# Feed-forwards: weights, row statistics and output bias taken in the output projection ahead of them

## The diff under test

The weights of a feed-forward move into an object, `FfnWeights`, that is made before the output projection and is handed to it. The projection's stage fetches the weights and the bias, and from tile 6 on makes one piece of a high part (ScalarE) and from tile 7 on one piece of a low part (VectorE) after each tile's own work. In the two plain feed-forwards the projection also takes each tile's row statistics on VectorE (`bn_stats`), and GpSimd, which copied the rows into the second accumulator, adds the output bias to them on the way. The feed-forward stage keeps no weight work; a plain one makes the means and roots of all 16 tiles in one chain, and has no bias add left. The loops of `out_project` over the tiles on ScalarE and VectorE are written out, for its other callers too. In the shifted feed-forwards the turned rows lie in the memory of the attention's output instead of a tile of their own.

```diff
+class FfnWeights:
+    def __init__(self, sb, w1, w2, b2row):
...
+        half = self.full // 2
+        self.pieces = [(self.w1s, self.w1h, self.w1l, slice(0, P), c) for c in range(KD)]
+        self.pieces += [(self.w2s, self.w2h, self.w2l, slice(0, P), c) for c in (slice(0, half), slice(half, self.full))]
+        if self.rest:
+            self.pieces.append((self.w2s, self.w2h, self.w2l, slice(0, self.rest), self.full))
+
+    def fetch(self, sp, bias_fetched, fetched):
+        sp.dma_start(self.b2s[:, :], self.b2row.to_broadcast([P, D])).then_inc(bias_fetched, 16)
+        sp.dma_start(self.w1s[:, :, :], self.w1.rearrange("(c p) f -> p c f", p=P)).then_inc(fetched, 16)
+        sp.dma_start(self.w2s[:, 0:self.full, :],
+                     self.w2[0:self.full * P, :].rearrange("(c p) f -> p c f", p=P)).then_inc(fetched, 16)
+        if self.rest:
+            sp.dma_start(self.w2s[0:self.rest, self.full, :], self.w2[self.full * P:, :]).then_inc(fetched, 16)
+
+    def high(self, act, t, fetched, made):
+        n = t - 6
+        if n == 0:
+            act.wait_ge(fetched, after(16 * (2 + (self.rest > 0))))
+        if 0 <= n < len(self.pieces):
+            raw, high, _, p, c = self.pieces[n]
+            act.activation(high[p, c, :], raw[p, c, :], ACT.Copy).then_inc(made, 1)
+
+    def low(self, dve, t, made):
+        n = t - 7
+        if 0 <= n < len(self.pieces):
+            raw, high, low, p, c = self.pieces[n]
+            dve.wait_ge(made, after(n + 1))
+            low_part(dve, low[p, c, :], raw[p, c, :], high[p, c, :])
...
 def ffn
...
-                act.wait_ge(w1_loaded, after(16))
-                act.activation(w1h[:, :, :], w1s[:, :, :], ACT.Copy).then_inc(w_high, 1)
...
-                act.wait_ge(w2_loaded, after(w2_all))
-                for p, c in w2_places:
-                    act.activation(w2h[p, c, :], w2s[p, c, :], ACT.Copy).then_inc(w_high, 1)
...
-                        dve.wait_ge(bias_added, after(t + 1 if acc is src else T))
+                        if acc is src:
+                            dve.wait_ge(bias_added, after(t + 1))
...
-                    first_group(dve, norm_step, xn, src, norm, turned, normed, split_w1)
+                    row_norms(dve, step, src, norm, 0, T, counted=True)
+                normalise(0)
+                split_x(0)
...
-                for n, (p, c) in enumerate(w2_places):
-                    pool.wait_ge(w_high, after(n + 2))
-                    low_part(pool, w2l[p, c, :], w2s[p, c, :], w2h[p, c, :]).then_inc(w2_split, 1)
-
-                with pool.Fori(0, T) as t:
-                    if acc is src:
+                if acc is src:
+                    with pool.Fori(0, T) as t:
                         pool.wait_ge(normed, after(t + 1))
-                    pool.tensor_tensor(acc[:, t, :], acc[:, t, :], b2s[:, :], ALU.add).then_inc(bias_added, 1)
+                        pool.tensor_tensor(acc[:, t, :], acc[:, t, :], b2s[:, :], ALU.add).then_inc(bias_added, 1)
...
 def out_project
...
+                if ahead is not None:
+                    ahead.fetch(sp, bias_fetched, fetched)
+                    sp.wait_ge(bias_fetched, after(16))
...
             def _(pool):
+                if also is not None:
+                    pool.wait_ge(bias_fetched, after(16))
                 with pool.Fori(0, T // 2) as i:
...
                         if also is not None:
-                            pool.tensor_copy(also[:, t, :], add_to[:, t, :]).then_inc(kept, 1)
+                            pool.tensor_tensor(also[:, t, :], add_to[:, t, :], ahead.b2s[:, :], ALU.add).then_inc(kept, 1)
...
             def _(act):
-                with act.Fori(0, T // 2) as i:
-                    for u in range(2):
...
+                for t in range(T):
...
+                    act.activation(OT[:, t % 2, :], k.ps[:, t % 2, 0:NB * P], ACT.Copy).then_inc(copied, 1)
+                    if ahead is not None:
+                        ahead.high(act, t, fetched, high_made)
...
             def _(dve):
...
                             half_stats(dve, halves, add_to, t - 1, stats_done)
+                        ahead.low(dve, t, high_made)
...
-                with dve.Fori(0, T // 2) as i:
-                    for u in range(2):
...
+                for t in range(T):
...
+                    dve.tensor_tensor(add_to[:, t, :], k.ps[:, 2 + t % 2, 0:D], add_to[:, t, :], ALU.add).then_inc(y_added, 1)
+                    if ahead is not None:
+                        ahead.low(dve, t, high_made)
+                    if also is not None:
+                        dve.wait_ge(y_added, after(t + 1))
+                        dve.tensor_tensor(also[:, t, :], also[:, t, :], add_to[:, t, :], ALU.add)
+                        dve.bn_stats(norm[:, 0:6, t], add_to[:, t, :])
...
 def out_project_turned
...
                 sp.dma_start(bs[:, :], brow.to_broadcast([P, D])).then_inc(b_loaded, 16)
+                ahead.fetch(sp, bias_fetched, fetched)
                 sp.dma_start(*meanwhile).then_inc(moved, 16)
...
+                pool.wait_ge(bias_fetched, after(16))
                 for t in range(T):
-                    pool.tensor_copy(also[:, t, :], add_to[:, t, :]).then_inc(kept, 1)
+                    pool.tensor_tensor(also[:, t, :], add_to[:, t, :], ahead.b2s[:, :], ALU.add).then_inc(kept, 1)
+
+            @block.scalar
+            def _(act):
+                for t in range(T):
+                    act.wait_ge(y_ready, after(t + 1))
+                    ahead.high(act, t, fetched, high_made)
...
                     dve.tensor_tensor(add_to[:, t, :], k.ps[:, t % 4, 0:D], add_to[:, t, :], ALU.add).then_inc(y_added, 1)
+                    ahead.low(dve, t, high_made)
                     dve.wait_ge(y_added, after(t + 1))
                     dve.tensor_tensor(also[:, t, :], also[:, t, :], add_to[:, t, :], ALU.add)
+                    dve.bn_stats(norm[:, 0:6, t], add_to[:, t, :])
```

More of the change, by code:

```diff
@@ L163, in rstd_of, with row_norms @@
     return norm[:, 7, bass.ds(t, 1)]
-def row_norms(dve, step, src, norm, first, n):
+def row_norms(dve, step, src, norm, first, n, counted=False):
     tmp = norm[:, :, first:first + n]
@@ L172, in row_norms @@
     before = step.n
-    for u in range(n):
-        ins = dve.bn_stats(stats[:, :, u], src[:, first + u, :])
-    step(ins)
+    if not counted:
+        for u in range(n):
+            ins = dve.bn_stats(stats[:, :, u], src[:, first + u, :])
+        step(ins)
     dve.tensor_tensor(mean, stats[:, 1, :], stats[:, 4, :], ALU.add)
@@ L190, in row_norms @@
         step(dve.scalar_tensor_tensor(out=rstd, in0=nw, scalar=1.5, in1=rstd, op0=ALU.add, op1=ALU.mult))
-    assert step.n - before == NORM_STEPS
+    assert step.n - before == NORM_STEPS - counted
 def normalise_group(dve, g, xn, src, norm, turned, normed):
@@ L368, in window @@
     return t // TB * SPAN + t % TB * P
-def ffn(nc, k, src, acc, w1, w2, gain, b1, b2row, glu=False, meanwhile=None, halves=None):
-    F = w2.shape[0]
+class FfnWeights:
+    def __init__(self, sb, w1, w2, b2row):
+        self.w1, self.w2, self.b2row, F = w1, w2, b2row, w2.shape[0]
+        self.full, self.rest = F // P, F % P
+        NB = self.full + (self.rest > 0)
+        self.w1s, self.w1h, self.w1l = (sb(n, [P, KD, w1.shape[1]], t)
+                                        for n, t in (("w1s", F32), ("w1h", F32R), ("w1l", F32R)))
+        self.w2s, self.w2h, self.w2l = (sb(n, [P, NB, D], t) for n, t in (("w2s", F32), ("w2h", F32R), ("w2l", F32R)))
+        self.b2s = sb("b2s", [P, D])
+        half = self.full // 2
[23 more added lines that the diff above has]
+            low_part(dve, low[p, c, :], raw[p, c, :], high[p, c, :])
@@ L374, in ffn @@
+def ffn(nc, k, src, acc, weights, gain, b1, norm, glu=False, meanwhile=None, halves=None, room=None):
+    F = weights.w2.shape[0]
     blocks = [(f, min(P, F - f)) for f in range(0, F, P)]
     NB = len(blocks)
-    full = F // P
-    rest = F - full * P
     RING = 4
+    w1h, w1l, w2h, w2l, b2s = weights.w1h, weights.w1l, weights.w2h, weights.w2l, weights.b2s
     with ExitStack() as held:
         sb = tiles(nc, held)
-        w1s, w1h, w1l = (sb(n, [P, KD, w1.shape[1]], t) for n, t in (("w1s", F32), ("w1h", F32R), ("w1l", F32R)))
-        w2s, w2h, w2l = (sb(n, [P, NB, D], t) for n, t in (("w2s", F32), ("w2h", F32R), ("w2l", F32R)))
-        b2s = sb("b2s", [P, D])
@@ L385, in ffn @@
         shifted = halves is not None
         xn = sb("xn", [P, GT, D])
-        xT = sb("xT", [P, KD, BATCH * SPAN] if shifted else [P, KD, GN])
+        if shifted:
+            xT = room[:, 0:KD * BATCH * SPAN].rearrange("p (c n) -> p c n", c=KD)
+        else:
+            xT = sb("xT", [P, KD, GN])
         edge = sb("edge", [P, 2, 2, KD, T]) if shifted else None
@@ L394, in ffn @@
         gl = sb("gl", [P, 2, GN]) if glu else None
-        norm = sb("norm", [P, 5, 2, T] if shifted else [P, 11, T])
+        if shifted:
+            norm = sb("norm", [P, 5, 2, T])
```

(95 more changed lines are left out.)

## The program it belongs to

```python
def _mha(x, y, ..., causal):
    ...
    x_out = x + o @ li1_w + li1_b
    h = jax.nn.gelu(_ln(x_out, ln3_g, ln3_b) @ li2_w + li2_b, approximate=False)   # 256 -> 1024
    return x_out + h @ li3_w + li3_b                                               # 1024 -> 256
x = x + _mha(x, x, a1..., causal=True)
x = _ln(x, ln2_g, ln2_b)
return x + _mha(x, ee, a2..., causal=False)

def _layer(x, wqkv, qs, ksc, wo, lg, lb, w1, b1, w2, b2):
    ...
    x = x + o @ wo
    h = shift_token(x)
    mu = h.mean(-1, keepdims=True)
    var = h.var(-1, keepdims=True)
    h = (h - mu) / jnp.sqrt(var + 1e-05) * lg + lb
    h = h @ w1 + b1                                 # 256 -> 2 * 682
    a, g = jnp.split(h, 2, axis=-1)
    h = a * jax.nn.gelu(g, approximate=False)
    return x + h @ w2 + b2                          # 682 -> 256
```

## Baseline

| What | Number |
|---|---|
| time, median of 3 runs (lowest to highest) | 3547.64 us (3547.48 to 3556.53) |
| the profiled execution's own time | 3545.5 us |
| its span | 3543.7 us |
| mean granted TensorE clock, share of full speed | 0.864 |
| busy: TensorE / VectorE / ScalarE / GpSimd | 2668.4 / 2131.1 / 1254.0 / 719.5 us |
| output projection of the first feed-forward (stretch read) | 967.0 to 1007.6 us |
| first feed-forward: stage begins, first product | 1007.61, 1018.70 us |
| low part of the first weight there (VectorE, 2048 columns) | 2.29 us |
| low part of the second weight there (GpSimd, 2048 columns) | 4.92 us |
| first feed-forward, 1032 to 1045 us: TensorE, VectorE busy | 5.18, 12.13 of 13.00 us |
| second feed-forward: stage begins, first product | 1376.54, 1387.87 us |
| last feed-forward (shifted): stage begins | 3008.34 us |

### Its profile

How to read it: one execution, slowest core, us unless ns; L and a number is a source line. 1 busy time by engine, 2 the same in 40 slices (tenths; PEclk the granted TensorE clock), 3 DMA queues, 4 the chain that set the end, 5 groups by cost and what they waited for, 6 DMA issues and landing times. The chain is left out here.

```text
span 3543.7 us, 50031 instructions
## 1 busy us (share of the span) xinstructions
PE 2668.4 (75%) x16058; PEld 2072.1 (58%) x16078; DVE 2131.1 (60%) x4233; ACT 1254.0 (35%) x2611; POOL 719.5 (20%) x969
## 2 busy tenths in 40 slices
PE   6985878888777696835886496799798798876363
PEld 4853445555466385835886284488673597655363
DVE  4657268888765577424765575944557643653364
ACT  1411267887722142202222052444214453211231
POOL 1011022222310003024222202211102211100543
PEclk8987989999989798957998698999899899885677
DMA  1011032222110001024221101000000000100432
GB/s 32 5 53 63 2 93 58 68 69 67 39 47 3 12 0 33 0 92 140 85 77 41 36 1 60 1 12 7 26 1 18 1 1 16 40 6 24 138 115 67
DMA packets 77234, 146.23 MB, mean 41 GB/s; under 512 B 13969, under 2 KB 46730, under 8 KB 75658
## 3 DMA queue, kind: packets, MB, share of 16 engines
q1 hardware_dynamic: 72457, 131.51, 12.2%
q0 software_dynamic: 4608, 12.59, 1.1%
HBM read 83.18 MB, written 27.26 MB: 31 GB/s over the span
## 5 line engine op out<-in xcount | busy, mean ns | idle before, releaser
L1365 DVE TENSOR_REDUCE neg<-ps 128x1 f32<-128x1024 f32 x256 | 313.0, 1223 | 102.2 <-PE ps L1256 95.9
L299 PE MATMUL ps<-w2h,hh 128*128 128x256 f32 x896 | 271.6, 303 | 90.9 <-DVE hl L293 64.0
L299 PE MATMUL ps<-xh,w1h 128*128 128x512 f32 (+2 forms) x704 | 259.1, 368 | 83.5 <-ACT hw L2657 28.7
L1317 ACT ACTIVATE x_rows<-ps,neg 128x1024 f32<-128x1024 f32 x256 | 285.9, 1117 | 41.0 <-DVE neg L1365 39.2
L300 PE MATMUL ps<-w2l,hh 128*128 128x256 f32 x896 | 261.7, 292 | 0.0
L301 PE MATMUL ps<-w2h,hl 128*128 128x256 f32 x896 | 261.2, 291 | 0.0
L300 PE MATMUL ps<-xl,w1h 128*128 128x512 f32 (+2 forms) x704 | 252.6, 359 | 0.0
L301 PE MATMUL ps<-xh,w1l 128*128 128x512 f32 (+2 forms) x704 | 251.0, 357 | 0.0
L299 PEld LDWEIGHTS ps<-w2h,hh 128*128 128x128 f32 x896 | 180.7, 202 | 105.1 <-issue 97.6
L1256 PE MATMUL ps<-kst,qst 128*128 128x512 f32 x512 | 192.4, 458 | 52.1 <-ACT x_rows L1317 27.4
L293 DVE TENSOR_TENSOR hl<-hw,hh 128x320 fp32r<-128x320 f32 (+3 forms) x304 | 223.0, 734 | 10.4
(11 more groups left out here) (354 smaller groups left out, 6168.9 us busy)
## 6 DMA issues: line engine op xcount, KB each, us to landing
qst<-q_high SPq DMA_DIRECT2D x128, 64.0 KB, 2.0
qst<-QT SPq DMA_DIRECT2D x128, 64.0 KB, 2.0
kst<-x_rows SPq DMA_DIRECT2D x64, 128.0 KB, 2.4
kst<-KT SPq DMA_DIRECT2D x64, 128.0 KB, 2.4
w1s<-in_L_ffn_c_fc SPq DMA_DIRECT2D x8, 1024.0 KB, 6.2
w2s<-in_L_ffn_c_proj SPq DMA_DIRECT2D x8, 1024.0 KB, 8.6
w1s<-in_L_ffn_w SPq DMA_DIRECT2D x8, 1024.0 KB, 6.8
w2s<-in_L_ffn_w SPq DMA_DIRECT2D x8, 1024.0 KB, 9.3
```

The costliest lines, as they stand in the source:

```text
L299: pe.matmul(out, lh, rh, start=start, stop=False)
L1317: act.activation(pr[:, n % 3, :], k.ps[:, 2 * (n % 2):2 * (n % 2) + 2, :].rearrange("p a n -> p (a n)"), ACT.Exp, bias=neg[:, n % 2:n % 2 ...
L1365: dve.tensor_reduce(neg[:, n % 2:n % 2 + 1], k.ps[:, 2 * (n % 2):2 * (n % 2) + 2, :], AX.XY, ALU.max, negate=True).then_inc(max_done, 1)
```

## Forecast, written ahead of the run

The prediction took VectorE to bound the plain feed-forwards' first group, with TensorE nearly full in the shifted ones afterwards. Its terms, -28 - 7 + 16 + 2 = -17 us, gave 3531 us, range 3517 to 3544.

## Measured

Run time went down by 0.85%.

The kernel after takes 3518.34 us (median of 5 runs, 3509.11 to 3521.49), the kernel before 3547.64 us beside it; the ratio is 0.9915, with a 95% interval of 0.9891 to 0.9939: 29 us faster, and 13 us below the predicted 3531.

The account below looks back on a forecast made before the run.

Parts of the forecast that it names:

- VectorE and not TensorE bounds the first group: Plain feed-forwards, first group: VectorE's statistics, narrow chain at about 0.65 us a link and later splits set the pace.
- the first output row would come 14 us sooner: Plain feed-forwards, first group: last split near 1031 instead of 1043.11, first output row 14 us sooner, 28 us for both.
- The reason given: Plain feed-forwards: separate statistics, second chain and GpSimd's work go; one 16-wide chain, about 3 us, remains at the entry.
- The shifted feed-forwards, forecast at 3.5 us each: VectorE's 2.98 us first-weight split, mostly hidden, goes; a 3.79 us split took 1.23 elsewhere; 7 us in all.
- the price of the work in the projections: Projections receive statistics, low parts and bias adds: about plus 6 and 10 us in plain pairs, 1 each in shifted.
- The contention on top: Plain pairs' projections: late-starting GpSimd bias adds hold up VectorE's copies, raising plus 2 and 6 us to 6 and 10.
- The sum: Whole kernel: -28 plain feed-forwards, -7 shifted, +16 plain pairs' projections, +2 shifted projections, giving -17 us.
- The way to a slower kernel: Late VectorE stalls TensorE in projections, clock falls, 20 us in each of two; first group gains half; 3558 us; slower 0.04.

## Review

### Why the prediction was right in direction and short by 13 us

The main cause of the measured gain, 3518.34 against 3547.64 us, is that GpSimd's 16 bias adds no longer run beside VectorE in the first group of the two plain feed-forwards. VectorE bounds that group, and before the change the adds, 11.1 us of work, held up most VectorE instructions that they met. With the bias adds alone moved into the projection, each plain feed-forward took about 117.4 us instead of 125, 15 of the 23.8 us that the whole change took off the two, and the ratio came to 0.9977. With the adds alone put back into the changed kernel, the two feed-forwards took 12.3 us more (7.2 with their projections, which gave 5.1 back), and the ratio went from 0.9915 to 0.9965.

The rest has two parts. With the row statistics alone put back into the feed-forwards, these and their projections together took 6.1 us more. And the shifted pairs, where the weights move and the turned rows lie in other memory, add 7.6 us (369.6 to 362.0). For the plain feed-forwards with their projections the traces, one execution each, give a ladder: 332.3 us before, 320.8 with the bias ahead, 312.5 with the row statistics ahead as well and one chain, and 316.5 with the weights ahead too, which is the change. A fall of TensorE's clock in the last group (last section), about 1.4 us each time, is in the third number once and in the fourth twice, so the weights' own cost is nearer 2.6 us than 4.

Point by point:

- That VectorE and not TensorE bounds the first group, and that the first output row would come 14 us sooner in each plain feed-forward: right to about a microsecond. It came 12.9 and 13.8 us sooner after the stage's start. The stages gained 11.5 and 12.3 us, because the last group took 1.4 us longer in each, by TensorE's clock (last section).
- The reason given was a second chain, the row of small instructions that makes means and roots from the statistics, at 0.65 us a link because GpSimd worked beside it; separate statistics, chain and GpSimd's work were to go together, with no share for each. GpSimd was rightly named, but the chain was only where its cost showed. Removing the second chain without moving GpSimd's work left the stages at 124.8 and 124.2 us. Holding GpSimd back until the chain was over brought the first output row 4.5 us later: the delay moved to the normalisation and the splits.
- The shifted feed-forwards, forecast at 3.5 us each: 3.3 and 3.1. The size was right, the reason incomplete: the split went from 3.79 to 1.23 us and VectorE's low part of 2.98 us went, but the normalisation from 2.12 to 3.43, as GpSimd's bias adds now meet it, and the wait for the row exchange fell from 7.57 to 4.56 us. That the weights' transfer had delayed the exchange is read from the traces (issuing its second DMA took 3.83 us, now 0.82) and was not isolated by a run.
- The step that failed is the price of the work in the projections, put at 6 and 10 us for the plain pairs and 1 each for the shifted, 18 in all. They cost 2.3 and 5.8, and the shifted ones came out 0.9 and 0.4 us shorter: 6.8 in all, 11 us less. Why the shifted ones came out shorter, with their loops written out as well, was not isolated. In the first projection either part alone fitted into VectorE's spare time, which was 0.51 us a tile (36.8 us with the low parts but not the statistics, 37.8 with the statistics but not the low parts, 38.1 before); only both together cost 2.3. Of the second projection's 5.8 us, 4.3 are a late start: GpSimd's first copy waits for the bias, and the first row is added 13.25 us after the stage's start instead of 8.95. With plain copies in place of the bias adds it came at 8.76 us and the stage took 45.4 us. The contention on top, reckoned into the 10 us, did not appear: VectorE's adds took 0.42 and 0.49 us, not the 0.84 and 0.61 of before, so that the 16 statistics fitted in with 0.54 us a tile to spare. With the bias adds alone moved it had appeared: 0.72 and 0.94 us, and no time to spare. The likely reason, that with the statistics in place the two engines' instructions meet at other points of a tile, is read from the timelines and not shown by a run. The four low parts made VectorE up to 3.6 us late, and it caught up before the end except for 2 us (first to last row added: 33.8 us, before 31.8).
- The sum came nearer than its terms: the feed-forwards gained 30.2 us where 35 were forecast, and that partly cancelled the 11 us by which the projections were overpriced. The stages account for 23.3 us, 6 more than the 17 forecast. What the median gained beyond that lies in stretches that the change does not touch, and its interval (22 to 39 us) includes both.
- The way to a slower kernel, a stall of TensorE in the projections with a fall of its clock, did not come: in the second, tiles still came every 2.17 us until the low parts, and in both the granted clock stayed at full speed from the first row add to the last.

The Trainium skill, page "SBUF — State Buffer", section "Who interferes with whom", says that VectorE and GpSimd share a pair of ports, that an instruction holds it whole and the other blocks, and that a VectorE instruction with two SBUF inputs, or in a two-port mode, is affected (with two inputs, by a GpSimd instruction that reads SBUF), while one with a single SBUF input outside these modes is not. The traces agree: beside GpSimd's adds a chain link went from 0.17 to 0.65 us and a low part of 512 columns from 0.69 to 1.09 us, while row statistics stayed at 0.33 us a tile (4.01 us for 12) beside GpSimd's 4.92 us low part, and the add from PSUM in the first projection stayed at 0.42 beside the bias adds.

### What to carry to other kernels

Before a chain of small VectorE instructions is merged, shortened or moved, look at what GpSimd does beside it: if each link takes as long as one GpSimd instruction, move GpSimd's work to a stage where VectorE has slack, because here delaying it within the same stage (first output row 4.5 us later) or merging the chain (0.2 and 0.4 us gained) only moved the delay. Test the parts of a bundled change one at a time: here the bias and the statistics brought the gain in the plain pairs, and the weights, the largest part of the edit, cost some 3 to 4 us there. When work is fetched ahead, see which engine waits first for the smallest transfer: one wait for a bias row delayed a whole projection by 4.3 us.

### What the hardware showed that was not expected

Beside GpSimd's adds the smallest VectorE instructions grew most in proportion. A link over 16 values a partition went from 0.17 to 0.65 us, and link and add followed each other at the same pace, 0.68 and 0.69 us, as if the two engines took turns. A rounding copy of 512 columns went from 0.42 to 0.94 us, a low part of 512 columns from 0.69 to 1.09.

In the last group of each plain feed-forward TensorE stands idle for 2.0 us before the second product, before and after the change. In the trace of the kernel after its granted clock fell behind that wait, from the full 2.4 GHz to the 1.2 GHz level for some 3 us; in that of the kernel before it did not. The lines of the second feed-forward's last group, for the kernel before, and then for the kernel after with one microsecond out of it:

```profile
1467.20:1491.80 24.60, 22.59 (x146) 20.39 (x145) 10.64 (x21) 5.52 (x8) 0.00 (x0) 1.00 0.00 1
```

```profile
1449.10:1475.10 26.00, 24.04 (x145) 21.79 (x145) 10.65 (x20) 5.52 (x8) 0.00 (x0) 0.93 0.00 1
...
1472.00:1473.00 1.00, 1.00 (x7) 1.00 (x6) 0.00 (x0) 0.00 (x0) 0.00 (x0) 0.50 0.00 0
```

The mean granted clock is 1.00 before and 0.93 after, and the group takes 26.0 instead of 24.6 us with the same work. It is not the change as such: of the sixteen last groups in the eight traces, eight took 26.0 or 26.1 us and the others 24.5 to 25.0. Both were long in the kernel before with GpSimd held back, and in the changed kernel with the statistics put back; with the weights put back only the first was, with the bias put back only the second, and with the bias alone moved neither. What decides it stays open. A difference of 1.5 us between two traces of a feed-forward can therefore be this alone.
